# Feed-forward network, norms and routing in groups of 4, 2 and 2 pairs instead of 4 and 4

## What was changed

The pairs of the network, of its norms and of the routing are taken in three groups, 0 to 3, 4 and 5, 6 and 7, and the programs of all engines interleave them anew. Group 1's network comes before the convolution of pairs 6 and 7. On GpSimd the placements of pairs 0 to 3 are split by powers of group 1. The routing constants are prepared later on GpSimd, and the loads of w96, ctxT, film_b and lag_sb change place. The moments of x1 are no longer taken: its mean is zero and its variance is worked out from that of the norm that made it. Half of the weights' exponentials go to ScalarE. Five matmuls on constants run before the expert tiles. At the end, rows are read from two queues with the 8 pairs of a partition lying together, and GpSimd and ScalarE take part of pairs 6 and 7.

```diff
+GROUPS = ((0, 4), (4, 6), (6, 8))
+XH_BANK = (4, 0, 5)
+FFN_BANKS = ((4, 7, 0, 1), (1, 7, 0, 1), (6, 3, 2, 5))
+F_BANK = (4, 7, 6)
+X2_BANK = (4, 1, 3)
+HALVES = ((0, 4), (4, 8))
...
 # SP: loads
+            sp.dma_start(w96_sb[:], w96).then_inc(s["in_w96"], 16)
+            sp.dma_start(ctxT_sb[:], ctxT).then_inc(s["in_ctx"], 16)
             sp.dma_start(film_b[:], film_bd).then_inc(s["in_film_b"], 16)
-            sp.dma_start(w96_sb[:], w96).then_inc(s["in_w96"], 16)
             sp.dma_start(bc_sb[:], bc.to_broadcast([P, BC_W])).then_inc(s["in_bc"], 16)
-            sp.dma_start(ctxT_sb[:], ctxT).then_inc(s["in_ctx"], 16)
...
 # SP: the end
-                for c, y in enumerate((yA, yB)):
-                    sp.dma_start(y[:, 4 * g:4 * g + 4], yo_d[N * c + 512 * g:N * c + 512 * g + 512]
-                                 .rearrange("(p r) d -> r p d", r=P)).then_inc(in_y[g], 16)
+                sp.dma_start(yA[:, 4 * g:4 * g + 4], yo_d[0:N].rearrange("(r p) d -> r p d", p=NP)[:, 4 * g:4 * g + 4]).then_inc(in_y[g], 16)
...
 # GpSimd
-            pool.wait_ge(s["in_route"], 16)
-            link(ts(before[:], part(route_sb, ROUTE, "before"), 0.0, None, add))
-            ts(upto[:], part(route_sb, ROUTE, "upto")[0:E], 0.0, None, add).then_inc(s["consts"], 1)
             pool.wait_ge(s["in_col"], 16)
             pool.wait_ge(s["in_state"], 16)
...
             last.then_inc(s["u"], 1)
-
+            pool.wait_ge(s["in_route"], 16)
+            link(ts(before[:], part(route_sb, ROUTE, "before"), 0.0, None, add))
+            ts(upto[:], part(route_sb, ROUTE, "upto")[0:E], 0.0, None, add).then_inc(s["consts"], 1)
...
-                    for g in range(2):
-                        half = slice(4 * g, 4 * g + 4)
-                        power(g)
-                        pool.wait_ge(s["pow"], npow[0])
-                        link(tt(nmr[:, half], mv[:, half, 0], rstd[:, half], mult))
-                        ts(nmr[:, half], nmr[:, half], -1.0, None, mult).then_inc(s["nmr"], 1)
+                    pool.wait_ge(s["pow"], npow[0])
+                    link(tt(again[:], rstd[:], rstd[:], mult))
+                    link(tt(again[:], again[:], mv[:, :, 1], mult))
+                    link(ts(again[:], again[:], EPS, None, add))
+                    tt(again[:], again[:], mhalf[:], ALU.pow).then_inc(s["again"], 1)
...
-            power(1)
+            xt_bias(1)
+            power(GROUPS[2])
+            xt_bias(2)
             ratio(0)
-            xt_bias(1)
...
-            for p in range(4):
+            for p in (0, 1):
                 for c in range(2):
                     place(p, c)
-            power(1)
-            power(1)
+            power(GROUPS[1])
+            for p in (2, 3):
+                for c in range(2):
+                    place(p, c)
+            power(GROUPS[1])
+            power(GROUPS[2])
+            power(GROUPS[2])
             for p in range(4, NP):
                 for c in range(2):
                     place(p, c)
-            ratio(1)
...
+            pool.wait_ge(in_y[1], 32)
+            pairs = slice(ON_POOL[0], NP)
+            link(tt(total[:, pairs], yA[:, pairs], repeat(w_tok[:, 0, pairs].unsqueeze(2), 2, D), mult))
+            tt(total[:, pairs], total[:, pairs], x2[:, pairs], add).then_inc(s["half_sum"], 1)
...
 # ScalarE
-            x2_copies(0)
             xh_copy(1)
-            second_rows(0)
             for c in range(HC):
                 gelu(1, c)
-            x2_copies(1)
-            second_rows(1)
+            x2_copies(0)
+            second_rows(0)
+            xh_copy(2)
+            for c in range(HC):
+                gelu(2, c)
+            for g in (1, 2):
+                x2_copies(g)
+                second_rows(g)
+            act.wait_ge(s["dl"], NG)
+            nc.scalar.activation(el[:, 4:8], dl[:, 4:8], ACT.Exp).then_inc(s["el"], 1)
+            nc.scalar.activation(sg[:, 0, 0:8], dl[:], ACT.Silu)
...
 # TensorE
-                if j:
+                if j and j < NT - 1:
                     pe.wait_ge(s["ysum"], j)
...
+            ffn_in(1)
             to_time(NP - 2)
+            ffn(1, 0)
+            ffn(1, 1)
+            to_spectra(NP - 1)
+            ffn(1, 2)
+            ffn(1, 3)
             rows_in(0)
-            to_spectra(NP - 1)
             to_time(NP - 1)
+            ffn_out(1, range(4, 6))
             router(0)
-            keep_warm(5, 3)
+            ffn_in(2)
             ranks(0)
-            ffn_in(1)
             for c in range(HC):
-                ffn(1, c)
-            ffn_out(1)
+                ffn(2, c)
+            ffn_out(2, range(6, 8))
             rows_in(1)
             router(1)
             ranks(1)
+            rows_in(2)
+            router(2)
+            ranks(2)
             tiles_of_experts()
-            pe.wait_ge(s["slot"], 4)
+            pe.wait_ge(s["slot"], 2 * NG)
             pe.wait_ge(s["tile_e"], 1)
+            keep_warm(5, 5)
...
 # VectorE
-                if p == 0:
-                    dve.wait_ge(s["x1"], NP)
-                    for g in range(2):
-                        moments(row(x1), g)
...
-            centred(0)
-            scaled(n, 0)
-            n = moments(row(x2p), 0)
+            q0, q1, q2 = GROUPS
             residual(NP - 3)
             residual_ends(NP - 3)
             spectra(NP - 2)
-            normed(n, row(x2), row(x2p), 0, s["x2"])
+            dve.wait_ge(s["xt"], NP - 2)
+            n1 = moments(row(xt), q1)
+            centred(0)
+            scaled(n, 0)
+            n = moments(row(x2p), q0)
+            normed(n1, row(xh), row(xt), q1, s["xh"])
             residual(NP - 2)
             residual_ends(NP - 2)
+            normed(n, row(x2), row(x2p), q0, s["x2"])
             spectra(NP - 1)
             residual(NP - 1)
             residual_ends(NP - 1)
             dve.wait_ge(s["xt"], NP)
-            n = moments(row(xt), 1)
+            n2 = moments(row(xt), q2)
             largest(0)
             taken(0)
-            normed(n, row(xh), row(xt), 1, s["xh"])
+            normed(n2, row(xh), row(xt), q2, s["xh"])
+            ffn_sum(1)
+            n1 = moments(row(xt2), q1)
             slots(0)
-            gates(0)
-            ffn_sum(1)
-            n = moments(row(xt2), 1)
             centred(1)
-            scaled(n, 1)
-            n = moments(row(x2p), 1)
-            normed(n, row(x2), row(x2p), 1, s["x2"])
+            scaled(n1, 1)
+            n1 = moments(row(x2p), q1)
+            gates(HALVES[0], 1)
+            normed(n1, row(x2), row(x2p), q1, s["x2"])
+            ffn_sum(2)
+            n2 = moments(row(xt2), q2)
+            centred(2)
             largest(1)
             taken(1)
+            scaled(n2, 2)
+            n2 = moments(row(x2p), q2)
             slots(1)
+            normed(n2, row(x2), row(x2p), q2, s["x2"])
+            largest(2)
+            taken(2)
+            slots(2)
             tile_map()
-            gates(1)
+            gates(HALVES[1], 2)
```

More of the change, by code:

```diff
@@ L62, with y_bank @@
 YRS = 4
+ON_POOL = (6, 7)
+def y_bank(j):
+    return 7 if j == NT - 1 else 6
 BROWS = 66
@@ L69, with group_of @@
 EARLY = 3
-FFN_BANKS = ((4, 7, 0, 1), (5, 7, 1, 3))
+GROUPS = ((0, 4), (4, 6), (6, 8))
+NG = len(GROUPS)
+XH_BANK = (4, 0, 5)
[3 more added lines that the diff above has]
+HALVES = ((0, 4), (4, 8))
+def group_of(p):
+    return next(g for g, (a, b) in enumerate(GROUPS) if a <= p < b)
 POWERS = (1, 2, 4, 8, 16, 32)
@@ L567, in xh_copy @@
             def xh_copy(g):
+                a, b = (D * p for p in GROUPS[g])
                 act.wait_ge(s["xhT_ps"], g + 1)
-                copy(xhT[:, 512 * g:512 * g + 512], bank[4 + g][:]).then_inc(s["xhT"], 1)
+                copy(xhT[:, a:b], bank[XH_BANK[g]][:, 0:b - a]).then_inc(s["xhT"], 1)
             def gelu(g, c):
+                a, b = (D * p for p in GROUPS[g])
                 act.wait_ge(s["h_ps"], HC * g + c + 1)
-                nc.scalar.activation(hT[:, c, 512 * g:512 * g + 512], bank[FFN_BANKS[g][c]][:], ACT.Gelu,
+                nc.scalar.activation(hT[:, c, a:b], bank[FFN_BANKS[g][c]][:, 0:b - a], ACT.Gelu,
                                      bias=b1g[:, c:c + 1]).then_inc(s["h"], 1)
@@ L629, in x2_copies @@
             def x2_copies(g):
-                cols = slice(512 * g, 512 * g + 512)
+                a, b = (D * p for p in GROUPS[g])
                 act.wait_ge(s["x2T_ps"], g + 1)
-                copy(x2T[:, cols], bank[4 + g][:]).then_inc(s["x2T"], 1)
+                copy(x2T[:, a:b], bank[X2_BANK[g]][:, 0:b - a]).then_inc(s["x2T"], 1)
             def second_rows(g):
-                act.wait_ge(s["x2"], 4 * g + 4)
-                for p in range(4 * g, 4 * g + 4):
+                act.wait_ge(s["x2"], GROUPS[g][1])
+                for p in range(*GROUPS[g]):
                     copy(xrows[:, p, 1, 0:D], xrows[:, p, 0, 0:D]).then_inc(s["x2b"], 1)
@@ L673, in _ @@
                     hidden_copy(j - 1)
```

(104 more changed lines are left out.)

104 lines of the change are left out of this document (54 added, 50 removed).

## The program it belongs to

```python
x = layernorm(x + attn(x))     # attn: convolution with a generated filter, by FFT
x = layernorm(x + xattn(x))    # below
x = layernorm(x + ffn(x))      # mixture of 8 experts, the best 2 of each token

def xattn(x_text):
    Q, K, V = x_text @ Wq, x_vision @ Wk, x_vision @ Wv
    attn = softmax over the 32 largest scores of each row     # 4 heads, then their mean
    c_t = attn_mean @ V
    x = layernorm(x_text, g_in, b_in)
    x = x * (1 + gate * scale_in(c_t)) + gate * shift_in(c_t)
    y = s4d(x)                                                # a convolution, by FFT
    y = y * (1 + gate * scale_out(c_t)) + gate * shift_out(c_t)
    xt = x_text + y
    h = gelu(layernorm(xt, g_ffn, b_ffn) @ W1 + b1) @ W2 + b2
    return layernorm(xt + h, g_out, b_out)

def ffn(x):
    gates, idx = softmax and places of the 2 largest of x @ router + bias
    return sum over the 2 experts of gate * (silu(x @ gate_w) * (x @ up_w)) @ down_w
```

## The kernel as it stood

| what | value |
|---|---|
| median of the runs | 269.9 us |
| the profiled execution's own time | 270.56 us |
| its span | 268.7 us |
| busy PE (TensorE) | 192.0 us, 71% |
| busy DVE (VectorE) | 164.0 us, 61% |
| busy POOL (GpSimd) | 123.9 us, 46% |
| busy ACT (ScalarE) | 99.7 us, 37% |
| rstd on POOL (L337) | 12 of 1045 ns |
| placements on POOL (L452) | 16 of 991 ns |
| products with the experts on PE (L968) | 138 of 427 ns |

### One profiled run, no edit

The page is one execution under the profiler, slowest core; times in us unless marked ns, Lnnn a source line. Parts: engine busy times, 40 slices in busy tenths (PEclk is TensorE's granted clock), DMA queues, the critical chain, the costliest instruction groups (busy, mean ns, idle before and its releaser), DMA issues.

```text
span 268.7 us, 4063 instructions
## 1 busy us (share of the span) xinstructions
PE 192.0 (71%) x982; PEld 136.0 (51%) x982; DVE 164.0 (61%) x830; ACT 99.7 (37%) x217; POOL 123.9 (46%) x171
## 2 busy tenths in 40 slices
PE   2989668688957969995888041029999999998000
PEld 1334524456744625773736030018889889887000
DVE  0529879997998899679591835043444434433085
ACT  2437427443664126731034020024555555453000
POOL 6038699776573194447167414800333233233211
PEclk9999955959998886999589655557999999999855
DMA  7999980002950000000001000111011111100232
GB/s 205 331 354 219 203 184 4 1 1 98 387 220 0 1 0 2 1 0 0 2 1 50 31 0 22 59 40 42 29 36 38 54 41 42 47 10 21 72 85 78
DMA packets 14749, 20.24 MB, mean 75 GB/s; under 512 B 1837, under 2 KB 9364, under 8 KB 14727
## 3 DMA queue, kind: packets, MB, share of 16 engines
q1 hardware_dynamic: 12615, 16.02, 21.5%
q0 software_dynamic: 1248, 2.12, 2.5%
q10 hardware_dynamic: 864, 1.85, 2.0%
HBM read 17.34 MB, written 7.89 MB: 94 GB/s over the span
## 4 chain that ended last, share of the span: by engine, by line
PE 36%; DVE 9%; issue 7%; POOL 5%; DMA 4%; ACT 3%; POOLq 1%; SPq 0%; DVEq 0%
PE bank L968 13%; PE bank L997 7%; PE bank L987 4%; PE bank L833 2%; POOL rows_d L452 2%; POOL rstd L337 2%; PE bank L849 2%; PE bank L841 1%; DVE stats L1098 1%; PE bank L732 1%; DMA PQ<-yo_d 1%; PE bank L921 1%; PE bank L957 1%; PE bank L806 1%; DVE x_sb L1224 1%
## 5 line engine op out<-in xcount | busy, mean ns | idle before, releaser
L472 POOL DMA_INDIRECT yo_d<-yrow,xt_in x23 | 22.4, 973 | 54.0 <-DVE yrow L1319 54.0
L968 PE MATMUL bank<-we,xTr 128*128 x138 | 39.9, 427 | 0.5 <-issue 0.5
L1313 DVE TENSOR_TENSOR hid<-sg,bank 128x512 f32<-128x512 f32 x23 | 15.8, 687 | 22.4 <-PE bank L968 22.4
L337 POOL TENSOR_TENSOR rstd<-ve,mhalf 128x4 f32<-128x4 f32 x12 | 12.5, 1045 | 35.2 <-DVE ve L1103 35.1
L968 PEld LDWEIGHTS bank<-we,xTr 128*128 128x128 f32 x138 | 25.6, 199 | 5.7 <-issue 1.0
L997 PE MATMUL bank<-wd,hT_sb 128*128 x184 | 24.5, 276 | 0.7 <-DVE yrow L1319 0.6
L997 PEld LDWEIGHTS bank<-wd,hT_sb 128*128 128x128 f32 x184 | 22.3, 192 | 1.1 <-issue 1.1
L452 POOL DMA_INDIRECT rows_d<-xrows,slot x16 | 15.9, 991 | 14.8 <-DVE slot L1265 8.1
L404 POOL TENSOR_TENSOR we<-raw,we 128x512 fp32r<-128x512 f32 x16 | 20.1, 1278 | 0.0
L1152 DVE MATCH_REPLACE8 left<-top,left 128x64 f32<-128x64 f32 x96 | 18.9, 206 | 0.0
L481 ACT ACTIVATE hT_sb<-bank 128x512 f32<-128x512 f32 x23 | 13.7, 597 | 12.6 <-PE bank L987 12.6
(11 more groups left out here) (252 smaller groups left out, 431.5 us busy)
## 6 DMA issues: line engine op xcount, KB each, us to landing
rows_d<-in_pads SPq DMA_DIRECT2D x1, 4680.0 KB, 32.7
raw<-in_experts SPq DMA_DIRECT2D x8, 512.0 KB, 6.8
wd<-in_experts SPq DMA_DIRECT2D x1, 2048.0 KB, 13.5
xt_in<-rows_d SPq DMA_DIRECT2D x23, 65.0 KB, 1.8
PQ<-yo_d SPq DMA_DIRECT2D x4, 256.0 KB, 3.8
w_sb<-in_w ACTq DMA_DIRECT2D x1, 836.0 KB, 7.3
x_sb<-in_x SPq DMA_DIRECT2D x2, 256.0 KB, 6.1
out<-PQ SPq DMA_DIRECT2D x2, 256.0 KB, 2.3
```

The costliest lines, as they stand in the source:

```text
L337: tt(rstd[:, half], ve[:, half], mhalf[:, half], ALU.pow).then_inc(s["pow"], 1)
L472: nc.gpsimd.indirect_dma_start(yo_d, bass.IndirectOffsetOnAxis(xt_in[:, j % XTS, D:D + 1].bitcast(I32), 0), yrow[:, j % YRS], None, bounds ...
L968: last = mm(o, x[:, a], weights(e, c, b), start=(n == 0), stop=(n == 2))
L1313: tt(hid[:, j % 2], sg[:, j % 2], bank[2 + j % 2][:], mult).then_inc(s["hid"], 1)
```

## Timing with the edit

Faster: a run takes 2.8% less time than it did.

The kernel takes 261.4 us (median of 4 runs, 260.51 to 263.02) where the kernel before takes 269.4 (4 runs). The ratio is 0.9719, with a 95% interval of 0.9647 to 0.9791: faster by 2.8%, or 7.6 us between the means of the counted runs, 261.6 and 269.1. The profiled execution took 260.81 us, its span is 259.0 (268.7 before).

The account below looks back on a forecast made before the run. Bounds: VectorE's wait for the filter spectrum, nearly full VectorE from about 20 to 124 us, then latencies for pairs 4 to 7 from 133 to 178. Sum: 269.9 - 3 - 2.3 - 1.5 - 2.2 + 1 = 261.9; predicted 262 us, 256 to 268.

Parts of the forecast that it names:

- The head: At the kernel's start, VectorE waits for filter spectrum AB behind GpSimd's wait for routing constants; removing that wait takes 3 us off.
- the copy held longer by the bias load film_b: In the head, without the routing wait, AB's copy on ScalarE is held by film_b, whose load now queues later.
- The second norm: Two sets of moments at 47.19 and 48.44 us leave a full VectorE, taking about 2.3 us off.
- The warming matmuls: At the experts' start, first six products took 2.92 us, later ones 1.40; five warming matmuls should give back about 1.5.
- The new end: At the tail, two queues shorten the 3.46 us read, pairs 6 and 7 are shared, bank wait goes: about 2.2 us.
- The network and routing in three groups: In the middle, fewer final placements and a halved last network against later pair 7 and powers: sum plus 1 us.
- four of the last eight placements: The last group has two pairs, so four placements, 1.27 us each with their gap, leave the end.
- Pair 7's residual: In the middle, it stands behind group 1's transposes, products and group 0's norm, about 4 us later.
- group 1's two powers: On in-order GpSimd, they stand behind four placements, twice, costing about 5 us each.

## Review

### Why the total was right and several of its terms were not

The main cause of the measured gain is the head. Before, GpSimd stood idle for 9.92 us until the routing constants landed at 14.94 us, although TensorE first uses them at 137 us. Its product amag, ScalarE's exponential and copy of the filter spectrum, and VectorE's first product with it stood behind that wait, to 18.48 us. With the two casts of the constants alone moved back on GpSimd, the kernel before took 264.1 and 265.4 us instead of 269.8 in the mean, and VectorE began at 13.33 us. What was won there reached the end: from VectorE's first search of the scores (the first MAX8) to the end of the span both took 226.8 us.

I forecast 262 us and 261.4 was measured, but by errors that cancel, which is luck in the sum. Five terms made it:

- The head, 3 us. The mechanism was right and the size too small: the filter spectrum came 4.65 us earlier in the trace, and with this part alone the kernel took 5.0 us less. I had the copy held longer by the bias load film_b, which goes out later now. ScalarE did take film_b first, but already at 12.40 us, and the copy followed at 13.44. VectorE began at 13.83 us, and at 14.18 and 14.61 in two more profiles with this order of loads, against 13.33 with the old one, so the later load ate little of the gain there. In the profile with the old end put back, whose execution is not counted, film_b came at 15.12 us and VectorE began at 16.55.
- The second norm, 2.3 us. Leaving out two sets of moments shortened the stretch from the first MAX8 to the first select from 7.76 to 5.43 us, and to 5.44 when it was done alone. Alone it took 1.6 us off the total by the ratio of the runs, with an interval of 0.4 to 2.8, and 0.8 us by their plain means.
- The warming matmuls, 1.5 us. This failed. Without them the expert phase, from the first product with an expert's weights to the last scatter, takes 68.81 us instead of 68.71. I had read the slow first products as the whole price; the clock that the matmuls raise is lost again, 0.76 and 0.60 of full speed in the first two tiles, after TensorE stood nearly idle waiting for the tokens. Without the warming it was 0.50 and 0.88 there, and the two tiles took 5.11 us instead of 5.03.
- The new end, 2.2 us. This failed too. From the last scatter to the end of the span it takes 18.61 us, 18.47 before, and 18.24 with the old end put back on the new kernel. I had read 3.46 us as the length of the read, but that row began only with the second of the two loads that VectorE's first sum waits for. From the start of the reads to VectorE's first sum two queues with longer rows took 4.00 us and one queue with short rows 3.93. VectorE lost 0.89 us beside GpSimd's share of the sums (2.03 instead of 1.14 us for four products), about what sharing won later. The Trainium skill, in "SBUF — State Buffer", section "SBUF: two separate sides", says that VectorE and GpSimd share one pair of ports, and that a GpSimd instruction or a VectorE one with two inputs in SBUF takes it as an exclusive lock for the whole instruction. The 0.89 us lost beside 1.35 us of GpSimd's work agree with it in kind; no run here tells the lock from another cause. What the end did win is 0.46 us: without its wait for the bank, the last down product lets the last scatter follow the one before it by 1.27 us, and by 1.73 with the wait put back.
- The network and routing in three groups (pairs 0 to 3, group 1 with pairs 4 and 5, group 2 with 6 and 7), plus 1 us. The sign was off, and one step failed: I took four of the last eight placements (GpSimd's writes of rows into their expert's place) off the end. They moved from behind the last slots to just ahead of them: group 1's four ran until 159.72 us, the last slots were ready at 159.53, and the last four began at 160.33. From the first start to the last the eight took 9.35 us, 9.00 before. The costs were there. Pair 7's residual ended 18.8 us behind VectorE's sum at the network's end of pairs 0 to 3 instead of 16.0, 2.8 us later where I had reckoned 4. Of group 1's two powers (GpSimd's reciprocal roots), for which I reckoned about 5 us each, the first waited 6.7 us behind placements and the second 3.3 (143.26 to 146.58). In sum the stretch from that sum to the last placement became 55.08 us from 55.77. With both powers moved ahead of the placements it took 51.86 us and the kernel 259.2 us, so this order of the queue cost about 3 us: 3.2 against the new kernel, 2.8 against the new kernel without the warming, which took 54.66 us in this stretch. The Trainium skill, in "PSUM — Partial Sum Buffer", section "Engine vs sequencer instructions", calls GpSimd's queue a strict FIFO. The trace agrees: the power was ready at 134.1 us and GpSimd idle until 135.69, yet the four placements queued ahead of it went first.

Groups, end and warming together, with the head and the norm put back, are worth 2.1 us (0.6 to 3.6) by the ratio of the runs and nothing by their plain means (269.73 against 269.78 us). Between the two lie the 0.7 us of the groups' stretch and the 0.46 us of the last down product; how much of them reaches the total is open. Two pieces of the difference between the two profiles are not assigned: 1.07 us in the loop over the pairs, a stretch that took 64.9 to 67.7 us over six profiles with no order by their form, and about 0.7 us of the expert phase, which took 69.4 to 70.4 us in the three profiles with its old form and 68.7 to 68.8 in three with the new one.

### What to carry to other kernels

Look at what an in-order engine waits for first and ask when that is used: a wait for constants that are needed 100 us later can hold the whole head. Moving it cost nothing here and won 5.0 us. When work is cut into smaller groups, queue the short operation that another engine waits for ahead of a row of long ones, or the cut wins little: that order alone was worth about 3 us here. Five matmuls that warm the clock and then leave TensorE nearly idle for 3.28 us won no more than 0.1 us; whether they pay where the work follows at once was not run. Before handing a part of VectorE's work to GpSimd, count what VectorE's own instructions lose beside it, here 0.89 us of a 1.14 us row.

### What the runs showed of the hardware that was not expected

- Loads of the head land 2.3 to 2.5 us earlier or later from one execution to another: the routing constants at 14.94 us in the profile of before and at 17.47 in that with only the norm changed, whose head has the same loads, and film_b at 10.91 and 13.22 us in the same two. VectorE's first product with the filter spectrum moved with the constants, from 18.48 to 21.01 us, so what a wait for a load costs differs by as much, and parts are better compared by stretches between marks.
- Behind the warming matmuls the granted clock stood at 1.00 (2.4 GHz) over 3.28 us in which TensorE worked 0.60, and only then fell, to 0.76 and 0.60, while TensorE was busy. A clock that is high when the work begins is not yet a clock that the work gets.
